# Routed rows written from a copy, and semaphores cleared one stage later, in a fused two-layer kernel

## The diff under test

Normalized rows and their scores stay in `rows`, without the token's number. A second tile, `row_now`, is filled from it by ScalarE in slice 13 once the writes of the batch before have landed, and VectorE puts the token's number there in slice 12. The indirect writes read `row_now` and begin in slice 13 instead of 12. VectorE's normalization waits for ScalarE's copy of the batch before instead of for the landed writes.
The empty rows live in a tile that lasts for the whole program, and the first stage ends without a wait for their transfers. The blocks in which GpSimd cleared semaphores are gone: SyncE clears a stage's semaphores during the next stage, and those of the last two stages are not cleared. Semaphores raised by transfers that may outlast a stage are allotted once for the program.

```diff
-    empty = sb("tok_empty", [128, RUN, ROW0])
+    empty = t.empty
...
             clear_sums(sp, t)
-            sp.wait_ge(t.sem.prefilled, 16 * BLOCKS0)
...
         @block.sync
         def _(sp):
+            t.clear_old(sp)
             with sp.Fori(0, B) as n:
...
+        self.rows_kept = sm("rows_kept")
...
-        self.rows = tile("rows", [TP, NT, ROW0])
+        self.rows, self.row_now = tile("rows", [TP, NT, TID0]), tile("row_now", [TP, NT, ROW0])
...
+        pool.wait_ge(self.rows_kept, m + 1)
...
-                                              self.rows[:, j, :], None, bounds_check=E0 * CAP - 1,
+                                              self.row_now[:, j, :], None, bounds_check=E0 * CAP - 1,
                                               oob_is_err=False).then_inc(self.sent, 16)
...
-        if k >= self.DOWN:
-            self.scatter(pool, m, 2 * (k - self.DOWN), 2)
-        if k < 5 and (not isinstance(m, int) or m > 0):
-            self.scatter(pool, m - 1, 8 + 2 * k, 2)
+        if k > self.DOWN:
+            self.scatter(pool, m, 2 * (k - self.DOWN - 1), 2)
+        if k < 6 and (not isinstance(m, int) or m > 0):
+            self.scatter(pool, m - 1, 6 + 2 * k, 2)
 
     def pool_end(self, pool):
-        self.scatter(pool, B - 1, 8, NT * K0 - 8)
+        self.scatter(pool, B - 1, 6, NT * K0 - 6)
         pool.wait_ge(self.sent, 16 * NT * K0 * B)
...
+        if k == self.DOWN + 1:
+            act.wait_ge(self.slots_ready, m + 1)
+
+            act.wait_ge(self.sent, 16 * NT * K0 * m)
+            nc.scalar.activation(self.row_now[:, :, 0:TID0], self.rows[:, :, :], ACT.Copy).then_inc(self.rows_kept, 1)
...
-            dve.wait_ge(self.sent, 16 * NT * K0 * m)
+            dve.wait_ge(self.rows_kept, m)
             dve.wait_ge(self.x_turned, m)
             for j in range(NT):
                 ins = nc.vector.tensor_scalar(self.rows[:, j, 0:D], t.h[:, ds(NT * m + j, 1), :].rearrange("p a d -> p (a d)"),
                                               self.mv[:, j, 0:1], self.rstd[:, j:j + 1], ALU.subtract, ALU.mult)
             ins.then_inc(self.xn_ready, 1)
-            step(nc.vector.tensor_copy(self.rows[:, :, TID0].bitcast(U32), self.tid[:, :]))
-            step(nc.vector.tensor_scalar(self.tid[:, :], self.tid[:, :], float(S), None, ALU.add))
...
             dve.wait_ge(self.sent, 16 * NT * K0 * m)
+            step(nc.vector.tensor_copy(self.row_now[:, :, TID0].bitcast(U32), self.tid[:, :]))
+            step(nc.vector.tensor_scalar(self.tid[:, :], self.tid[:, :], float(S), None, ALU.add))
             nc.vector.tensor_scalar(self.slots[:, :, :], self.best[:, :, :], -1.0, FAR, ALU.mult, ALU.add).then_inc(self.slots_ready, 1)
...
-    y_added = [sm(f"y_added{u}") for u in range(2)]
...
             load(0, True)
+            t.clear_old(sp)
             with sp.Fori(1, rounds) as i:
...
-    slot_copied, sent, = sm("slot_copied"), sm("sent")
+    slot_copied, sent = sm("slot_copied"), t.sem.sent1
...
-    y_made, y_ready, y_added = sm("y_made"), sm("y_ready"), sm("y_added")
...
-        sem.based, sem.sent0 = new_sem("based"), new_sem("sent0")
+        sem.based = new_sem("based")
+        sem.sent0, sem.sent1, sem.added1 = new_sem("sent0"), new_sem("sent1"), new_sem("added1")
+        sem.added0 = [new_sem(f"added0{u}") for u in range(2)]
...
+        t.empty = sb("empty", [128, RUN, ROW0])
...
+        old = []
+
+        def clear_old(eng):
+
+            while old:
+                eng.sem_clear(old.pop())
+
+        t.clear_old = clear_old
+        kept = [ExitStack()]
+
         def phase(body):
 
+            used, held = [], ctx.enter_context(ExitStack())
+
+            def phase_sem(name):
+                used.append(held.enter_context(nc.semaphore(name)))
+                return used[-1]
+
             with ExitStack() as inner:
-                used = []
-
-                def phase_sem(name):
-                    used.append(inner.enter_context(nc.semaphore(name)))
-                    return used[-1]
-
                 body(phase_sem, inner)
-                with nc.Block() as block:
-                    @block.gpsimd
-                    def _(pool):
-                        for one in used:
-                            pool.sem_clear(one)
+            kept.pop().close()
+            kept.append(held)
+            old.extend(used)
```

More of the change, by code:

```diff
@@ L1005, in attention_out, with _ @@
     with nc.Block() as block:
+        @block.sync
+        def _(sp):
+            t.clear_old(sp)
         @block.gpsimd
@@ L1757, in experts0 @@
     y_made, y_ready, x_free = sm("y_made"), sm("y_ready"), sm("x_free")
-    y_added = [sm(f"y_added{u}") for u in range(2)]
+    y_added = t.sem.added0
     x = [sb(f"x{u}", [128, ROW0]) for u in range(DEEP)]
@@ L2459, in experts1 @@
     h_made, s_ready, s_turned, g_ready = sm("h_made"), sm("s_ready"), sm("s_turned"), sm("g_ready")
-    y_made, y_ready, y_added = sm("y_made"), sm("y_ready"), sm("y_added")
+    y_made, y_ready, y_added = sm("y_made"), sm("y_ready"), t.sem.added1
     w2s = sb("w2s", [128, E1, MC, D])
```

## The computation

```python
h = _L0_tok_ref(x, ...)                      # 8 images x 256 rows x 256
h = jnp.concatenate([h, txt], axis=1)        # 333 rows in each batch
h = h + _L0_attn_ref(_layernorm(h), ...)
h = h + _L0_ffn_ref(_layernorm(h), ...)      # E=64, K=6, CAP=128
h = h + _L1_attn_ref(_layernorm(h), ...)
h = h + _L1_ffn_ref(_layernorm(h), ...)
# the routing inside _L0_ffn_ref
scores = jax.nn.softmax(xf @ gate_w.T, axis=-1)
_, idx = jax.lax.top_k(scores + gate_b, K)
xb = jnp.zeros((E, CAP, D)).at[se, pos].set(xf[tok], mode='drop')
h = silu(einsum(xb, w1)) * einsum(xb, w3); yb = einsum(h, w2)
y = zeros.at[tok].add(yb[...] * weight)
z = silu(xf @ ws1.T) * (xf @ ws3.T) @ ws2.T
```

## The kernel as it stood

| | before |
|---|---|
| median of 3 runs | 2390.17 us (2387.74 to 2391.51) |
| the profiled execution | 2385.86 us, span 2384.1 us |
| TensorE matmuls busy | 1792.7 us (75%) |
| VectorE / ScalarE / GpSimd busy | 933.0 / 599.6 / 591.0 us |
| stage 3, 310 to 900 us: TensorE / VectorE / ScalarE / GpSimd busy | 440.24 / 288.63 / 195.16 / 211.88 us of 590 |
| granted TensorE clock, stage 3 | 0.76 of full speed |

### Its profile

One profiled execution on the slowest core, in us unless ns is written; L12 is line 12 of the kernel. 1 busy time (PEld: TensorE's weight loads), 2 busy tenths in 40 slices (PEclk: granted clock), 3 DMA queues, 4 the chain that ended last, 5 costly groups with the idle time before them and its releaser, 6 DMA issues. The chain is left out here.

```text
span 2384.1 us, 38139 instructions
## 1 busy us (share of the span) xinstructions
PE 1792.7 (75%) x9811; PEld 1217.2 (51%) x9812; DVE 933.0 (39%) x2784; ACT 599.6 (25%) x1432; POOL 591.0 (25%) x526
## 2 busy tenths in 40 slices
PE   8808579878898537995783888976858507999998
PEld 6604235444454226885442656754646305676765
DVE  5505457655653212332663556622331002222222
ACT  1102134333334102221330334532312001111111
POOL 3302200444443443443112000010012431212121
PEclk9955568878877668998785789988968858999999
DMA  4423643434320007997568768404002233222121
GB/s 106 148 97 86 107 49 46 57 43 43 43 26 8 8 8 211 267 271 182 146 170 110 67 53 71 36 1 183 12 21 67 76 101 128 34 34 34 34 33 26
DMA packets 212289, 193.44 MB, mean 81 GB/s; under 512 B 56327, under 2 KB 191977, under 8 KB 208900
## 3 DMA queue, kind: packets, MB, share of 16 engines
q1 hardware_dynamic: 162164, 170.02, 33.6%
q0 software_dynamic: 50064, 22.67, 7.1%
HBM read 119.69 MB, written 89.31 MB: 88 GB/s over the span
## 5 line engine op out<-in xcount | busy, mean ns | idle before, releaser
L1521 POOL DMA_INDIRECT disp<-a_r_rows,a_r_slots x144 | 195.6, 1358 | 296.0 <-issue 241.8
L1338 ACT ACTIVATE a_probs<-a_pt 111x333 f32<-111x333 f32 x384 | 158.1, 447 | 239.1 <-PE a_pt L1261 236.8
L1376 DVE TENSOR_REDUCE a_nmax<-a_ps 111x1 f32<-111x333 f32 x384 | 168.1, 496 | 111.7 <-PE a_ps L1244 107.3
L2507 PE MATMUL e_ph<-w1s,e_xT 128*128 x392 | 178.9, 600 | 0.6 <-ACT e_xT L2561 0.6
L2527 PE MATMUL e_py<-e_w2s,e_g 128*128 x784 | 177.4, 380 | 1.0 <-DVE e_g L2599 1.0
L924 DVE TENSOR_REDUCE a_nmax<-a_ps 111x1 f32<-111x111 f32 (+2 forms) x384 | 128.4, 382 | 100.0 <-PE a_ps L796 97.0
L2634 POOL DMA_INDIRECT out<-e_y,e_who x49 | 75.7, 1546 | 349.6 <-DVE e_y L2605 349.6
L2527 PEld LDWEIGHTS e_py<-e_w2s,e_g 128*128 128x128 f32 x784 | 145.4, 190 | 19.3 <-issue 1.7
L899 ACT ACTIVATE a_probs<-a_pt 111x333 f32<-111x333 f32 (+2 forms) x384 | 108.3, 356 | 170.6 <-PE a_pt L812 170.6
L1261 PE MATMUL a_pt<-a_qst,a_kst 99*111 (+1 forms) x384 | 128.4, 388 | 22.1 <-DMA a_qst<-rowmax 15.0
L2568 ACT ACTIVATE e_silu<-e_ph 128x512 f32<-128x512 f32 x98 | 58.5, 597 | 315.4 <-PE e_ph L2507 315.4
(11 more groups left out here) (311 smaller groups left out, 3247.3 us busy)
## 6 DMA issues: line engine op xcount, KB each, us to landing
e_w<-in_w SPq DMA_DIRECT2D x64, 352.0 KB
e_w<-in_w SPq DMA_DIRECT2D x64, 176.0 KB
disp<-tok_empty SPq DMA_DIRECT2D x8, 1284.0 KB, 8.3
e_x<-disp SPq DMA_DIRECT2D x64, 160.5 KB, 4.5
disp<-blank SPq DMA_DIRECT2D x8, 1088.0 KB, 7.6
w1s<-in_ew SPq DMA_DIRECT2D x8, 1024.0 KB, 16.0
e_w2s<-in_ew SPq DMA_DIRECT2D x8, 1024.0 KB, 11.8
a_qst<-split SPq DMA_DIRECT2D x96, 83.2 KB
```

Of the source, the lines that this page charges most:

```text
L1338: nc.scalar.activation(probs[h % (2 * NGROUP)][:, i, q0:S], p_t[:, (NT * h + i) % n_banks, q0:S], ACT.Exp).then_inc(exp_made, 1)
L1376: nc.vector.tensor_reduce(nmax[:, j, h:h + 1], p_s[:, j, 0:w], AX_X, ALU.max, negate=True).then_inc(s_max, 1)
L1521: self.nc.gpsimd.indirect_dma_start(t.disp0, bass.IndirectOffsetOnAxis(ap=self.slots[:, j, k:k + 1], axis=0), self.rows[:, j, :], None, bo ...
L2507: mm = nc.tensor.matmul(p_h[m][:, :], xT[u][:, c, :], t.w1s[:, ds(e, 1), c, HALF * m:HALF * m + HALF].rearrange("p a n -> p (a n)"), start ...
```

## On the chip

Faster: a run takes 3.7% less time than it did.

| | before | changed |
|---|---|---|
| median | 2389.87 us (2387.74 to 2391.51, 4 runs) | 2300.89 us (2296.26 to 2307.48, 4 runs) |
| ratio to before | | 0.963, 95% interval 0.9605 to 0.9655 |
| profiled execution, its span | 2385.86, 2384.1 us | 2301.58, 2299.7 us |
| TensorE's wait for the normalized rows | 66.2 us | 20.2 us |
| from 310 us to the end of the third stage | 590 us (to 900) | 518 us (to 828) |

The account below looks back on a forecast made before the run. The prediction took VectorE's wait for landed writes, which holds TensorE, to be on the first attention stage's path, with GpSimd's inverse deviation next. It summed 2390 - 36 - 13 = 2341 us, range 2308 to 2370 us, 8 times in 10.

Parts of the forecast that it names:

- That the wait lies on the stage's path: 310 to 900 us: nothing else fills the holes of VectorE's 70.6 us and TensorE's 66.2 us waits.
- 6 us saved in each of 7 batches, 42 us in all: Ahead of a batch's rows: landed-writes wait goes, VectorE next waits for GpSimd's inverse deviation; about 6 us saved per batch.
- the later start of the writes: Indirect writes move behind a ScalarE copy and start an estimated 2 to 3 us later.
- Less 6 us for eight copies and for matmuls at a lower granted clock: First attention stage: copies and slower matmuls take back 6 us of the 42 us, leaving 36 us.
- 1.5 us off at each of nine stage ends, 13 us: Stage ends: clears leave the path between barriers, an estimated 1.5 us off at each of 9, 13 us.
- Nothing for the dropped wait for the empty rows: First stage's end: priced at nothing, as issuing zero fills held SyncE until 167 us anyway.
- ScalarE, waiting for the slots ahead of its copy, holds TensorE up, and the kernel ends at 2413 us: ScalarE delays its next exponentials, 9 us in 8 batches, 72 us against 49 gained; slower by over 0.2%: chance 0.04.

Follow-up runs that it names:

- The routing part alone: Kernel before plus ScalarE's row copy and indirect writes from it one slice later, stage ends untouched: 2326.98 us against 2394.27 us, ratio 0.9732.
- the stage ends alone: Kernel before with only stage ends, clears and empty rows changed, routing side task as before: 2369.73 us against 2396.30 us, ratio 0.9896.

## Review

### Why the prediction was wrong in size

**Main cause.** The third stage stopped waiting for landed writes. A batch's rows are its normalized tokens, its slots their places in the table of experts; batches count from 1 to 8. Before, VectorE could write a batch's rows only when the 18 indirect writes of the batch before had landed, and TensorE, whose next matmuls in the program are those of the rows, stood still with it for 66.2 us in 7 batches; afterwards for 20.2. Putting that one wait back into the changed kernel brought it from 2300.9 to 2387.0 us, near the kernel before (2394.3 in the same runs, ratio 0.998, 0.9952 to 1.0007). The routing part alone is worth 67 us, the stage ends alone 27 us.

**That the wait lies on the stage's path: right.** From the start of one batch's slots to the start of the next batch's rows, the stretch with the wait in it, passed 255.6 us in seven batches together, and now pass 201.0.

**6 us saved in each of 7 batches, 42 us in all: too small, 54.6 us.** Two terms failed. The first is the 6 us itself, which does not follow from the prediction's own times. It had VectorE free at 507.6 us and the inverse deviation, which GpSimd makes behind most of the writes, ready at 509.4 and by its own count 0.3 to 1.3 us earlier after the change (3.3 us of writes less, a start 2 to 3 us later). The rows started at 517.94, so by these times about 9 us are saved, not 6. The second is the later start of the writes, put at 2 to 3 us: the first write starts 2.3 us behind the slots, after 1.2 before, so 1.1 us later in four batches in the middle of the stage (1.0 to 3.4 in the other three). So ahead of batch 3's rows the inverse is ready 28.7 us behind the slots instead of 30.5, at the moment VectorE comes. The limit does exist: in the last two batches, where VectorE has little attention work left, it waits 22.1 us for the inverse, and that, not the wait for landed writes, is what is left of the 70.6 us. The gain is 6.8 us in each of these two and 8.2 us in each of the other five.

**Less 6 us for eight copies and for matmuls at a lower granted clock: wrong in sign, a gain of 13.8 us.** This is the largest miss. The copy took 1.00 us and moved TensorE little; ScalarE's idle time ahead of it is 16.9 us in the whole stage, and what of it is lost is contained in the stretches from a batch's rows to its slots, which got shorter all the same (192.0 to 178.2 us together). The clock of the stage did not fall, it rose, from 0.76 to 0.82 of full speed. The prediction priced the stall by its length alone. But in the kernel before TensorE comes out of each of the seven stalls at a granted clock of 0.50, and stays there for at least 8 to 12 us in batches 3 to 8, for 2 us in batch 2. It pays for it in the attention's own matmuls: eight of them with the values take 1.34 us at 520.91 us, at 0.50, and eight take 0.77 us at 533.09 us, at 1.00. The timeline of clock around one stall of 10.2 us shows it (matmuls resume at 519.05; columns as window, length, busy time (instructions) of TensorE, its weight loads, VectorE, ScalarE and GpSimd, clock, DMA share, GB/s), in the kernel before:

```profile
500.00:504.00 4.00, 4.00 (x18) 1.76 (x16) 2.88 (x10) 1.45 (x5) 3.28 (x3) 0.50 0.10 5
504.00:508.00 4.00, 4.00 (x19) 2.40 (x19) 1.76 (x5) 2.30 (x6) 3.39 (x3) 0.50 0.12 14
508.00:512.00 4.00, 0.82 (x4) 0.38 (x3) 0.00 (x0) 0.45 (x1) 3.35 (x5) 0.93 0.94 122
512.00:516.00 4.00, 0.00 (x0) 0.00 (x0) 0.00 (x0) 0.00 (x0) 1.21 (x2) 0.50 1.29 112
516.00:520.00 4.00, 0.95 (x5) 0.95 (x6) 1.80 (x7) 0.00 (x0) 0.00 (x0) 0.50 0.33 24
520.00:524.00 4.00, 4.00 (x21) 2.27 (x20) 2.30 (x7) 1.85 (x4) 0.00 (x0) 0.50 0.00 0
524.00:528.00 4.00, 4.00 (x22) 2.39 (x22) 1.07 (x3) 0.79 (x2) 0.00 (x0) 0.50 0.00 0
528.00:532.00 4.00, 4.00 (x10) 2.57 (x9) 1.33 (x3) 1.15 (x3) 0.00 (x0) 0.50 0.00 0
532.00:536.00 4.00, 4.00 (x23) 2.26 (x22) 2.74 (x8) 1.35 (x4) 0.00 (x0) 0.96 0.00 0
```

For 13 us behind the stall TensorE is fully busy at 0.50. The low clock ahead of the stall, back at 0.93 when it begins, is another matter: the changed kernel has it in the same batch too (0.50 from 488 to 496 us), and where it comes from was not tried. With 17 matmuls of no use put into the wait in the kernel before, while VectorE waited as long as before, the stretches behind it shrank in batches 3 to 6 from 117.5 to 106.7 us, where the change brought them to 102.7, and their clock rose from 0.73 to 0.75 before to 0.95 to 0.98: TensorE's idle time, not the writes, lowers the clock there. The changed kernel, without the wait, has 0.91 to 1.00 in these batches. Batch 2 lost little (0.92 behind a stall of 6.1 us).

**1.5 us off at each of nine stage ends, 13 us: too small.** The gaps shrank by 17.7 us, 2.0 us each, and the ends changed alone made the kernel 26.6 us faster (15 to 35 by the interval); what makes up the other 9 us stays open.

**Nothing for the dropped wait for the empty rows: right.** The empty rows had landed by 134.9 us, and SyncE was issuing zero fills until 167.91. The gap at the first stage's end shrank by 3.1 us; that at the third's, where no such wait was dropped, by 3.0.

**ScalarE, waiting for the slots ahead of its copy, holds TensorE up, and the kernel ends at 2413 us: did not come.** This was named as the strongest way to a slower kernel. In the batches in the middle of the stage ScalarE stood idle 0.9 to 1.0 us for the slots, where 9 us of loss were needed.

**The sum.** Forecast 36 + 13 = 49 us; measured by parts 67 + 27, and 89 in one. Of the 40 us between, by the traces, 20 lie in the term for copies and clock (13.8 instead of -6), 13 in the wait (54.6 instead of 42) and 5 in the stage ends (17.7 instead of 13).

### What to carry to other kernels

Price a stall of TensorE by its length and by the time of the matmuls behind it at the lower clock, read off the granted clock behind a stall that the kernel already has (0.50 at first behind all seven): here 54.6 us of wait carried 13.8 us more. Take it from several stalls: one of 3.3 us left the clock at 0.74 behind it and one of 6.1 us at 0.92. Before a wait is taken out, look for the next one that stands behind it, and compute when its event comes relative to when the engine arrives, apart for the batches in which all engines have work and for the last ones, in which they run dry. A small copy on an engine with room can cut a whole transfer chain out of a loop, since the copy (1.00 us) frees the source, where ahead of batch 3 it was free only 39 us behind the slots, with the last write landed.

### What the runs showed of the hardware

Work without use can pay: seventeen matmuls per batch, thrown away, made the kernel before 20 us faster (0.9932, 0.9907 to 0.9957), with the wait for the writes as long as before (72.2 us).

How long the last indirect write takes to land differs from batch to batch. In the kernel before, 3.7 to 5.3 us pass from the end of the last write's instruction on GpSimd to VectorE's release in four batches, in which SyncE's loads of queries and keys run at the same time, and 1.4 to 1.6 us in the last three, in which they don't. One of each (columns as above; the last but one is the share of the DMA engines):

```profile
512.69:517.94 5.25, 0.00 (x0) 0.00 (x0) 0.00 (x1) 0.00 (x0) 0.52 (x2) 0.50 1.07 87
715.32:716.68 1.36, 0.00 (x0) 0.00 (x0) 0.00 (x1) 0.00 (x0) 0.52 (x1) 1.00 0.08 2
```

The loads were not taken away in any run, so that they are the cause is likely and not shown. From the start of the last write's instruction to the release are 2.7 to 2.9 us in the three batches without loads, and 5.0 to 6.6 us in the four with them.
